# Three PSUM banks for row maxima, with the turned maxima placed in the ring of the score products

**Profiler page.** The page is one execution under the profiler, slowest core; times in us unless marked ns, Lnnn a source line. Parts: engine busy times, 40 slices in busy tenths (PEclk is TensorE's granted clock), DMA queues, the critical chain, the costliest instruction groups (busy, mean ns, idle before and its releaser), DMA issues.

```text
span 583.0 us, 10164 instructions
## 1 busy us (share of the span) xinstructions
PE 512.4 (88%) x2770; PEld 312.0 (54%) x2770; DVE 379.9 (65%) x1083; ACT 305.7 (52%) x755; POOL 251.6 (43%) x428
## 2 busy tenths in 40 slices
PE   1999789899899899999798699899888868999991
PEld 1556344445445445545445363453442758999990
DVE  7351678678688578778478557887842346555652
ACT  2723146736737636737634743475672444666650
POOL 7343046345255245354245114556620016777441
PEclk9975589999999899999999988999978779999996
DMA  5059925817707807618606520468251001153113
GB/s 170 19 133 293 310 58 136 206 23 173 191 6 172 196 2 179 139 22 193 155 10 153 128 53 3 109 138 327 59 152 40 1 15 37 57 157 123 51 52 121
DMA packets 43446, 66.52 MB, mean 114 GB/s; under 512 B 14912, under 2 KB 27456, under 8 KB 43168
## 3 DMA queue, kind: packets, MB, share of 16 engines
q1 hardware_dynamic: 40384, 60.59, 40.2%
q0 software_dynamic: 2496, 5.15, 2.7%
q10 hardware_dynamic: 512, 0.13, 0.1%
HBM read 26.10 MB, written 16.99 MB: 74 GB/s over the span
## 4 chain that ended last, share of the span: by engine, by line
PE 63%; DVE 14%; DMA 7%; issue 6%; SPq 4%; ACT 4%; POOL 1%; ACTq 0%; DVEq 0%; POOLq 0%
PE bank L1407 12%; PE bank L1442 11%; PE bank L1428 9%; PE bank L1335 5%; PE bank L1647 5%; DVE m L1016 4%; DMA stack<-mrow 3%; DVE bank L1021 3%; PE bank L1639 3%; SPq L443 2%; PE bank L1339 2%; ACT probs L791 2%; PE bank L1626 1%; DMA stack<-content 1%; PE bank L1632 1%
## 5 line engine op out<-in xcount | busy, mean ns | idle before, releaser
L791 ACT ACTIVATE probs<-bank 128x512 f32<-128x512 f32 (+3 forms) x384 | 171.6, 491 | 144.8 <-PE bank L1428 142.3
L1407 PE MATMUL bank<-stack 120*128 120x512 f32 (+2 forms) x384 | 152.3, 406 | 16.7 <-DVE m L1021 8.1
L1428 PE MATMUL bank<-stack 121*128 121x512 f32 (+2 forms) x384 | 153.0, 429 | 7.5 <-DMA stack<-mrow 4.7
L680 POOL TENSOR_SCALAR_AFFINE_SELECT probs<-probs 128x128 f32<-128x128 f32 x256 | 73.6, 300 | 142.7 <-ACT probs L791 140.3
L1407 PEld LDWEIGHTS bank<-stack 120*128 120x128 f32 x384 | 74.9, 196 | 100.7 <-DVE m L1021 40.3
L1016 DVE TENSOR_REDUCE m<-bank 128x1 f32<-128x512 f32 x128 | 88.0, 688 | 20.6 <-PE bank L1407 19.9
L1428 PEld LDWEIGHTS bank<-stack 121*128 121x128 f32 x384 | 72.1, 196 | 53.6 <-ACT probs L791 31.3
L1021 DVE CUSTOM_DVE_ANT_0 bank<-bank,mask 128x128 f32<-128x128 f32 (+3 forms) x128 | 62.4, 506 | 34.7 <-PE bank L1407 33.9
L1442 PE MATMUL bank<-probs,vals 128*9 128x512 f32 (+3 forms) x768 | 83.7, 515 | 0.1
L1021 DVE CUSTOM_DVE_ANT_0 bank<-bank,mask,m 128x128 f32<-128x128 f32 (+3 forms) x128 | 71.0, 555 | 14.8 <-PE bank L1407 6.3
L1261 DVE TENSOR_TENSOR hid<-bank,sg 128x352 f32<-128x352 f32 x46 | 24.1, 523 | 34.9 <-ACT sg L908 33.2
(11 more groups left out here) (173 smaller groups left out, 725.5 us busy)
## 6 DMA issues: line engine op xcount, KB each, us to landing
stack<-rot_kh SPq DMA_DIRECT2D x64, 128.0 KB, 2.4
stack<-rot_qh SPq DMA_DIRECT2D x64, 128.0 KB, 2.4
stack<-content SPq DMA_DIRECT2D x16, 384.0 KB
stack<-rot_kl SPq DMA_DIRECT2D x32, 128.0 KB, 2.4
content<-probs SPq DMA_DIRECT2D x8, 512.0 KB, 5.4
stack<-rot_ql SPq DMA_DIRECT2D x32, 128.0 KB, 2.5
gu_in<-gate_up SPq DMA_DIRECT2D x8, 352.0 KB, 6.0
slot_x<-empty SPq DMA_DIRECT2D x4, 520.0 KB, 4.4
```

The lines of the kernel that those rows point to most:

```text
L680: pool.affine_select(out=tri_p, in_=tri_p, compare_op=ALU.is_ge, fill=0.0, base=0, pattern=[[1, P]], channel_multiplier=-1).then_inc(maske ...
L791: act.activation(probs[c][:, j, p_off(c, kt):p_off(c, kt) + width], ST[(before(c, j) + kt) % len(ST)][:, at:at + width], ACT.Exp, scale=SC ...
L1407: pe.matmul(MX[n % len(MX)][:, 0:width], qs[p][0:QK, j, q0:q0 + P], ks[p][0:QK, j, k0:k0 + width], start=True, stop=True).then_inc(mx_done, 1)
L1428: pe.matmul(ST[n % len(ST)][:, 0:width], ks[p][0:QK + 1, j, P * kt:P * kt + P], qs[p][0:QK + 1, j, q0:q0 + width], start=True, stop=True). ...
```

**Starting point.**

| what | value |
|---|---|
| median of 3 runs | 585.29 us (579.42 to 586.14) |
| the profiled execution's own time | 584.87 us |
| span of the profiled execution | 583.0 us |
| TensorE (PE) busy | 512.4 us, 88% |
| VectorE (DVE) busy | 379.9 us, 65% |
| ScalarE (ACT) busy | 305.7 us, 52% |
| GpSimd (POOL) busy | 251.6 us, 43% |

**Task.**

```python
q = jnp.concatenate([q_content, q_rope], axis=-1)
k = jnp.concatenate([k_content, k_rope], axis=-1)
scale = 1.0 / jnp.sqrt(jnp.float32(q.shape[-1]))
scores = jnp.einsum('bhqd,bhkd->bhqk', q, k) * scale
causal = jnp.tril(jnp.ones((Tx, Tx), dtype=bool))
scores = jnp.where(causal[None, None], scores, jnp.float32(-jnp.inf))
attn = jax.nn.softmax(scores, axis=-1)
out = jnp.einsum('bhqk,bhkd->bhqd', attn, v)
```

**Change tried.** Bank 6, which held the turned maxima, becomes the third bank of MX. The turned maxima (`turn_max`, 8 to a unit) now take entries in the ring ST, between the scores, in the order in which TensorE issues them. A table TURNS says in which slot each turn stands: three of the eight stand one or two slots later than before. A write to the ring waits for the reader of the entry three back, be it an exponential or a copy of maxima. At the start, the waits for the banks' earlier contents are moved.

```diff
+TURNS = {(0, 2): (2, False), (0, 5): (3, False), (2, 2): (4, False), (3, 2): (5, False), (4, 4): (6, False),
+         (6, 0): (7, False), (6, 4): (0, True), (7, 2): (1, True)}
+AHEAD = 2
+def ring():
+
+    scores, turns, e = {}, {}, 0
+    for s in range(ITEMS):
+        c, j = s // HG, s % HG
+        for k in range(SLOTS):
+            for kt in SCORES[c][k]:
+                scores[before(c, j) + kt], e = e, e + 1
+            if (s, k) in TURNS:
+                turns[TURNS[s, k][0]], e = e, e + 1
+    return scores, turns, e
+def score_entry(u, n):
+
+    return AHEAD + RING * u + RING_SCORE[n]
+def turn_entry(u, m):
+
+    if u == 0 and m < AHEAD:
+        return m
+    return AHEAD + RING * (u - 1 if m < AHEAD else u) + RING_TURN[m]
...
-        MX, ST = bank[0:2], bank[2:5]
-        PV, MT, WK = bank[5], bank[6], bank[7]
+        MX, ST = [bank[0], bank[1], bank[6]], [bank[4], bank[2], bank[3]]
+        PV, WK = bank[5], bank[7]
...
-                act.activation(mrow[:, m % 2, :], MT[0:KT, 0:P], ACT.Copy, scale=-1.0).then_inc(mrow_ok, 1)
+                act.activation(mrow[:, m % 2, :], ST[turn_entry(v, m) % len(ST)][0:KT, 0:P], ACT.Copy, scale=-1.0)\
+                   .then_inc(mrow_ok, 1)
...
+            def wait_bank(entry):
+
+                was = next((e for e in range(entry - len(ST), -1, -len(ST)) if e in reader), None)
+                if was is not None:
+                    pe.wait_ge(*reader[was])
+
             def turn_max(u, m):
                 c, j = m // HG, m % HG
                 wait(pe, mx_read, PER_UNIT * u + before(c, j) + WORK[c])
-
-                wait(pe, mrow_ok, 8 * u + m)
-                pe.transpose(MT[0:KT, 0:P], m4[:, j, :], ident[:, :]).then_inc(mt_done, 1)
+                wait_bank(turn_entry(u, m))
+                pe.transpose(ST[turn_entry(u, m) % len(ST)][0:KT, 0:P], m4[:, j, :], ident[:, :]).then_inc(mt_done, 1)
...
-                wait(pe, exp_done, PER_UNIT * u + n + 1 - len(ST))
+                wait_bank(score_entry(u, n))
...
             for n in range(LEAD):
                 m, k = chunk_of(n)
+                if n == len(MX) - 1:
+
+                    pe.wait_ge(conl, 5)
                 max_chunk(0, m, k)
 
                 if n >= KT + 1 and (n - 1) % KT == 0:
-                    if n == KT + 1:
-
-                        pe.wait_ge(conl, 5)
+                    if n == 2 * KT + 1:
+                        pe.wait_ge(conl, 6)
                     turn_max(0, n // KT - 1)
```

More of the change, by code:

```diff
@@ L73, in plan @@
     n = LEAD + SLOTS * s + k
[L74 to L79, removed]
+    return n >= PER_UNIT, n % PER_UNIT
+TURNS = {(0, 2): (2, False), (0, 5): (3, False), (2, 2): (4, False), (3, 2): (5, False), (4, 4): (6, False),
[11 more added lines that the diff above has]
+    return scores, turns, e
+RING_SCORE, RING_TURN, RING = ring()
+def score_entry(u, n):
[4 more added lines that the diff above has]
+    return AHEAD + RING * (u - 1 if m < AHEAD else u) + RING_TURN[m]
 PRODUCTS = {(q // 2, 3 * (q % 2)): q for q in range(8)}
@@ L791, in weigh @@
                 act.activation(probs[c][:, j, p_off(c, kt):p_off(c, kt) + width],
-                               ST[(before(c, j) + kt) % len(ST)][:, at:at + width], ACT.Exp,
+                               ST[score_entry(u, before(c, j) + kt) % len(ST)][:, at:at + width], ACT.Exp,
                                scale=SCALE).then_inc(exp_done, 1)
@@ L833, in expert_high @@
                 act.activation(gu_h[:, c], gu_in[:, c], ACT.Copy).then_inc(guh_ok, 1)
-            for m in range((LEAD - 2) // KT):
+            for m in range(AHEAD):
                 max_copy(0, m)
@@ L861, in _ @@
                                 continue
-                            _, _, m, nxt = plan(at, k0)
+                            m, nxt = TURNS.get((at, k0), (None, False))
                             if m is not None and not (nxt and last):
@@ L1229, in _ @@
                     for k in range(SLOTS):
-                        nxt, n, _, _ = plan(s, k)
+                        nxt, n = plan(s, k)
                         if not (nxt and last):
@@ L1408, in max_chunk @@
                           start=True, stop=True).then_inc(mx_done, 1)
+            reader = {turn_entry(u, m): (mrow_ok, 8 * u + m + 1) for u in range(UNITS) for m in range(ITEMS)}
+            reader.update({score_entry(u, n): (exp_done, PER_UNIT * u + n + 1)
+                           for u in range(UNITS) for n in range(PER_UNIT)})
+            def wait_bank(entry):
+                was = next((e for e in range(entry - len(ST), -1, -len(ST)) if e in reader), None)
+                if was is not None:
+                    pe.wait_ge(*reader[was])
             def turn_max(u, m):
@@ L1424, in score @@
                     pe.wait_ge(ld_m[j], 32 * u + 16 * (c + 1))
-                wait(pe, exp_done, PER_UNIT * u + n + 1 - len(ST))
+                wait_bank(score_entry(u, n))
                 q0 = CH * c + CH - width
-                pe.matmul(ST[n % len(ST)][:, 0:width], ks[p][0:QK + 1, j, P * kt:P * kt + P],
+                pe.matmul(ST[score_entry(u, n) % len(ST)][:, 0:width], ks[p][0:QK + 1, j, P * kt:P * kt + P],
                           qs[p][0:QK + 1, j, q0:q0 + width], start=True, stop=True).then_inc(st_done, 1)
@@ L1523, in _ @@
                             score(u, c, j, kt)
-                        nxt, n, m, turn_nxt = plan(s, k)
+                        nxt, n = plan(s, k)
+                        m, turn_nxt = TURNS.get((s, k), (None, False))
                         if not (nxt and last):
```

**Effect.** Slower: a run takes 0.8% more time than it did.

| | median | lowest to highest | runs |
|---|---|---|---|
| before | 579.8 us | 576.41 to 586.14 us | 20 |
| changed | 585.89 us | 579.1 to 591.18 us | 20 |

The ratio is 1.008, with a 95% interval of 1.0048 to 1.0112: the change costs 0.8%, some 5 us. The profiled executions took 584.87 us and 588.57 us, with spans of 583.0 and 586.8 us.

A forecast was written before the change was run, and what follows sets the result against it. The prediction took TensorE as the bound in the attention, busy 41.8 to 43.7 of each 44 us. About 12 us gained and 3 lost gave 585.3 - 9 = 576 us, range 566 to 586 us.

The forecast's parts named there:

- That maxima wait for VectorE, and a third bank shortens it: Attention, weight loads of the maxima: idle for VectorE for 59 us in 120 cases; a third bank lets chunks run further ahead.
- The gain, taken as 12 us: Maxima in attention: 8 to 12 us of matmul-side idle time removed, plus a few us; about 12 us gained.
- few us more: Attention: weight loads let go earlier hide behind the product before, adding a few us to the gain.
- The loss, taken as 3 us: Score ring: a sixth more entries add some 5 us of load waits, 2 counted as lost; 3 us lost in all.
- The way to the other side that was named, 598 us: Turns waiting for exponentials stall TensorE's queue and the scores behind: 64 x 0.4 = 25 us lost; slower had chance 0.07.
- A turn must still wait for the last read of its item: Turns of maxima: this wait gives back some of the freedom where a turn keeps its slot; no separate size given.
- That the start does not change: Start of the kernel: expected to stay as it was, with no gain or loss.

**Why the prediction was wrong.**

The forecast was 576 us from 585.3, a gain of 1.6%; the change made the kernel 0.8% slower (585.89 us against 579.8, ratio 1.008, 1.0048 to 1.0112). The time lies in the range of 566 to 586 us, near its upper end, on the wrong side of no change. The 585.3 us were the median of three runs; over 20 runs the kernel before takes 579.8 us, so the forecast gain would have meant about 571 us.

**The main cause.** The turned maxima in the ring of three banks cost 2.1%, and the third bank for maxima gives back 1.3%. With the turns in the ring and two banks for maxima the kernel took 592.53 us against 581.32 us (ratio 1.021, 1.0159 to 1.026); with a fourth bank in that ring it took 580.11 against 579.32 us (1.0002, 0.9972 to 1.0032). A bank that a turn holds is missing to the scores, and a bank that a score holds is missing to the turns. All waits of scores for the copy stand in the second half of a unit, where an item has eight scores in place of four.

**That maxima wait for VectorE, and a third bank shortens it: right.** The loads of these products waited 59 us for VectorE before and 30.4 us after, and their idle time on the matmul side fell from 16.7 to 6.7 us.

**The gain, taken as 12 us: too high.** By the runs the third bank is worth 1.2 to 1.3% of 581 us, or 7 to 7.5 us: 1.3% with the turns in the ring (1.021 to 1.008), 1.2% with no turns at all (0.9977 to 0.9854). The intervals leave room for some 3 to 11 us, so 12 us lie just outside. The forecast took 8 to 12 us of idle time on the matmul side as removed. The kernel before has 8.1 + 2.6 = 10.7 us for VectorE there and the changed kernel 3.3 us, so 7.4 us went, and the "few us more" from loads that hide better did not come. Part of the new lead ends at the turns, which wait some 8 us for VectorE where they had waited 0.5.

**The loss, taken as 3 us: this is the step that failed.** It measured 2.1% of 581 us, or 12 us (9 to 15 us by its interval). It was sized as a count, a sixth more entries in the ring and so a sixth more, 5 us, of the scores' load waits for exponentials. That row barely moved: 31.3 us before and 32.0 us with the turns in the ring alone. The price stands at two places that the count left out. The first is the order of the readers. ScalarE takes the copy of a turn one slot after it, behind exponentials of scores that were written after the turn, so the score three entries behind the turn waits for one exponential (0.6 us) and one copy (0.25 us) more than before: 17.7 us of load waits that did not exist, and 5.0 us on the matmul side. The second is the turn's own wait: it needs the exponential of the score three entries ahead of it, where it had a bank of its own before. Each turn's wait put down to the reader that finished last, this comes to 9.5 us of load waits and 6.8 us on the matmul side. With the copy moved ahead of those exponentials and nothing else changed, the kernel took 578.44 against 581.32 us (ratio 0.9975, 0.9933 to 1.0017) where the changed kernel has 1.008, so the order alone costs about 1% (0.5 to 1.6%). With a fourth bank in the ring, and the order left as it was, the whole loss goes away, and with it every turn's wait for an exponential. That these waits make up the rest of the 2.1% is likely, but no run takes them out alone.

**The way to the other side that was named, 598 us: right in kind, too large in size.** It had each turn wait 0.2 us for an exponential and the scores behind it as long again, 25 us in all. The turns' wait for an exponential came to 6.8 us in 64 turns on the matmul side, about 0.1 us each (the profile's row, which goes by the last semaphore that moved, has 4.8 us). The scores behind wait 5.0 us there, for the copy. The loss was half of the 25 us, and that was still enough against the gain.

**A turn must still wait for the last read of its item: right**, though the sum had no term for it; it comes to some 8 us of load waits and 2.6 us on the matmul side. **That the start does not change** also held: the first copy of maxima lies at 65.36 us against 66.11.

**Where three turns were moved by one or two slots:** with that alone the kernel took 580.98 against 579.32 us (ratio 1.0013, 0.9977 to 1.0049), nothing that can be told from zero.

**The clock** is not the cause of the ring's loss: the kernel with the ring alone has a mean granted clock of 0.918 over its six runs, the kernel before 0.919 over 23 runs of the same chip. It does seem to take a part in the net result. Over its 20 runs the changed kernel has 0.911. Runs of one and the same kernel are longer when it is lower: the kernel before took 576.08 us at 0.928 and 587.89 us at 0.900, the changed kernel 579.10 us at 0.929 and 591.18 us at 0.900. At like clocks the change costs some 3 us by these pairs, so an estimate from them is that up to 3 of the 5 to 6 us go with the lower clock. Where it falls, the traces show only in part. In the profiled execution it fell to 1.2 GHz after 2.1 us of idle time at 360 us and stayed there for 15 us; the kernel before has a fall at 200 us (0.66 over 5 us, after an idle time of 1.7 us for a DMA). All three kernels with three banks for maxima have the lower mean (0.909 to 0.911), and so does the one with two banks and no transposes (0.908), so whether the longer lead brings it stays open. It also makes a single pair of traces a poor scale for differences under 1%.

**What to carry to other kernels.**

Price a bank that is put into a shared ring by the readers and not by the number of entries: write down the order in which the banks are written and the order in which they are read, and see for each write which read it now waits for, in both directions: the old entries behind the new one, and the new one behind the old. If one reader takes an entry later than its place in the ring, every such entry costs the reads that overtake it. A bank taken from one buffer for another is worth its gain only if the ring that lends it has depth to spare; here the gain of 1.3% was real and the loan cost 2.1%.

**What the runs showed that had not been expected.**

- The 64 transposes of maxima show no price in time with two banks for maxima: without them the kernel took 581.41 against 581.32 us (ratio 0.9977, 0.9931 to 1.0022), although TensorE is 88% busy and each row of them shows 0.27 us. With three banks and no ring entries, leaving them out took the ratio from 1.008 to 0.9854. The mean clock of the runs with two banks and no transposes is 0.908 against 0.919, so what was saved may have gone there; no run separates it.
- Most of the idle time of weight loads costs nothing: with the turns in the ring the loads of maxima wait 53 us for VectorE with two banks and 30.4 us with three, so the third bank takes away 22.6 us, and the time gained by it is 7 to 7.5 us.
- The releaser that a row names can be the wrong one where an instruction waits for two semaphores. With the ring alone the rows put 6.3 us of the turns' load waits down to VectorE; by the order of the instructions all but 0.5 us of the turns' waits were for exponentials.
- The kernel before with the three turns moved, compared with the kernel before itself, has one unit shorter in its trace (between the copies of items at 148 and 191 us, 41.22 in place of 42.81 us) and another as long (that from the copy at 236 us, 41.27 against 41.00 us), and the timed runs show no difference (ratio 1.0013). One unit of one trace decides nothing.
